# Block products of a Toeplitz filter: three triangular products per unit rewritten as five smaller ones with differences

### What does this kernel compute?

```python
def _stu_conv(phi, u, n):          # causal convolution of u with K = 16 filters
    ...
    U_plus = irfft(Vf[None, :, :, None] * Uf_p[:, :, None, :], n=n, axis=1)[:, :sl]
    U_minus = irfft(Vf[None, :, :, None] * Uf_m[:, :, None, :], n=n, axis=1)[:, :sl]
    ...
def _compute_spectral(u, sigma, phi, Mpp, Mpm):
    U_plus, U_minus = _stu_conv(phi, u, PADDED_SL)
    out = einsum('btkd,k,kde->bte', U_plus, s, Mpp)
    out = out + einsum('btkd,k,kde->bte', U_minus, s, Mpm)
```

### Which lines change?

Output blocks 1 and 2 are built from shared products. The call with input block u0 is made on two runs of 136 columns, 256 columns apart (one call), which gives h0 u0 and h2 u0; h0 u2 is added onto the second run. A second bank receives h1's columns times u1 of 136 columns, and 128 columns of the strips' differences (h1 - h0) times (u0 - u1). VectorE adds: output block 1 is the first bank's block 0 plus the second bank's product plus the difference product, output block 2 is its first bank's run plus the second bank's product. So a unit has calls of 272, 136, 136 and 128 columns. Every unit is now moved by ScalarE (two runs of 136) and then by three VectorE additions. The differences of strips (HDE, HDO) and of inputs (UTD) are made by VectorE, the first two strip differences in the normalisation ahead of the third block, the other six between units. Three pairs of banks rotate instead of six banks.

```diff
+        HDE = arena[:, 4 * T:4 * T + NK * P].rearrange("p (k t) -> p k t", k=NK)
+        HDO = arena[:, 4 * T + NK * P:4 * T + NK * (2 * P + 1)].rearrange("p (k t) -> p k t", k=NK)
+        UTD = TMP[:, 64 * C:64 * C + 2 * P].rearrange("p (c m) -> p c m", c=2)
...
+        def spans(ap, step):
+            return bass.AP(ap.tensor, ap.offset, [ap.ap[0], [step, 2], [1, QE]])
...
-            for u in range(0, 64, 2):
-                a.wait_ge(s["u_done"], u + 1)
+            for u in range(64):
+                a.wait_ge(s["u_first"], u + 1)
...
-                a.activation(UEV[:, u % 8, :], bank(u % 6), ACT.Copy).then_inc(s["uev_act"], 1)
+                a.activation(spans(UEV[:, u % 8, :], 2 * P), spans(PS[:, 2 * (u % 3), :], QE), ACT.Copy).then_inc(s["uev_act"], 1)
...
-            norm(2, X, lambda h: half(XN, h))
+            def strip_step(g, odd):
+                k = slice(4 * g, 4 * g + 4)
+                if odd:
+                    ins = v.tensor_tensor(HDO[:, k, :], HO[:, k, P:2 * P + 1], HO[:, k, 0:P + 1], ALU.subtract)
+                else:
+                    ins = v.tensor_tensor(HDE[:, k, :], HE[:, k, P:2 * P], HE[:, k, 0:P], ALU.subtract)
+                ins.then_inc(s["strip_diff"], 1)
+
+            def first_strips():
+                v.wait_ge(s["strip_in"], 32)
+                strip_step(0, 0)
+                strip_step(0, 1)
+
+            norm(2, X, lambda h: half(XN, h), None, first_strips)
...
+            v.tensor_tensor(UTD[:, 0, :], UT[:, 0, :], UT[:, 1, :], ALU.subtract).then_inc(s["ut_diff"], 1)
...
+            v.tensor_tensor(UTD[:, 1, :], UT[:, 4, :], UT[:, 5, :], ALU.subtract).then_inc(s["ut_diff"], 1)
-            for u in range(1, 64, 2):
+            for u in range(64):
+                y, low = UEV[:, u % 8, :], PS[:, 2 * (u % 3) + 1, :]
                 v.wait_ge(s["u_done"], u + 1)
-                if u >= 8:
-                    v.wait_ge(s["mix_done"], u // 4 - 1)
-                v.tensor_copy(UEV[:, u % 8, :], bank(u % 6)).then_inc(s["uev_dve"], 1)
+                v.wait_ge(s["uev_act"], u + 1)
+                v.tensor_tensor(y[:, P:2 * P], low[:, 0:P], y[:, 0:P], ALU.add).then_inc(s["uev_sum"], 1)
+                v.tensor_tensor(y[:, 2 * P:NPH], low[:, 0:QE], y[:, 2 * P:NPH], ALU.add).then_inc(s["uev_sum"], 1)
+                v.wait_ge(s["uev_sum"], 2 * u + 1)
+                v.tensor_tensor(y[:, P:2 * P], low[:, QE:QE + P], y[:, P:2 * P], ALU.add).then_inc(s["uev_dve"], 1)
+                if u % 16 in (4, 8) and u < 48:
+                    strip_step(u // 16 + 1, u % 16 // 8)
...
-                if u >= 6:
-                    t.wait_ge(s["uev_act" if u % 2 == 0 else "uev_dve"], (u - 6) // 2 + 1)
-                for i in range(3):
-                    n = NPH - P * i
...
+                if u >= 3:
+                    t.wait_ge(s["uev_act"], u - 2)
+                for kk in range(4):
+                    at = strips[:, 4 * g + kk, shift:]
+                    mm(spans(PS[32 * kk:32 * kk + 32, high, :], QE), UT[:, 4 * c, q], spans(at, 2 * P), True, False)
+                for kk in range(4):
+                    at = strips[:, 4 * g + kk, shift:shift + QE]
+                    last = mm(PS[32 * kk:32 * kk + 32, high, QE:2 * QE], UT[:, 4 * c + 2, q], at, False, False)
+                last.then_inc(s["u_first"], 1)
+                if u >= 3:
+                    t.wait_ge(s["uev_dve"], u - 2)
+                for kk in range(4):
+                    at = strips[:, 4 * g + kk, P + shift:P + shift + QE]
+                    mm(PS[32 * kk:32 * kk + 32, low, 0:QE], UT[:, 4 * c + 1, q], at, True, False)
...
+                for kk in range(4):
+                    at = steps[:, 4 * g + kk, shift:shift + P]
+                    last = mm(PS[32 * kk:32 * kk + 32, low, QE:QE + P], UTD[:, c, q], at, False, False)
                 last.then_inc(s["u_done"], 1)
...
-                t.wait_ge(s["uev_act"], 2 * grp + 2)
-                t.wait_ge(s["uev_dve"], 2 * grp + 2)
+                t.wait_ge(s["uev_dve"], 4 * grp + 4)
```

More of the change, by code:

```diff
@@ L46 @@
 LE, LO = NPH + 127, NPH + 128
+QE = NPH - 2 * P
 MAGIC = 12582912.0
@@ L227, in build @@
             "wmx_part wmx_rows wmx_row wmx_bc q_sc q_chain cq_chain cq_done x2_ready q_xin cc_done cv_relu cv_q x3_ready x3_sum "
-            "wexp w_fill w_soft u_mixed w_chain sg_ready d_chain d_ready taps_in stacked g_scaled g_made g_out ends_zero ends_in lags_in ut_done ut_act ut_dve u_plain u_done uev_act uev_dve mix_done y_ready stored"
+            "wexp w_fill w_soft u_mixed w_chain sg_ready d_chain d_ready taps_in stacked g_scaled g_made g_out ends_zero ends_in lags_in ut_done ut_act ut_dve ut_diff strip_diff u_plain u_first u_done uev_act uev_sum uev_dve mix_done y_ready stored"
         ).split()}
@@ L996, in _ @@
             norm(3, X1, lambda h: URV[:, 1023 - h * HT:1023 - (h + 1) * HT:-1], None, summed)
+            v.wait_ge(s["x3_sum"], 1)
+            v.wait_ge(s["ut_act"], 1)
+            v.tensor_tensor(UTD[:, 0, :], UT[:, 0, :], UT[:, 1, :], ALU.subtract).then_inc(s["ut_diff"], 1)
             v.wait_ge(s["ut_done"], 2)
             v.tensor_copy(UT[:, 4:7, :], PS[:, 5, 0:3 * P].rearrange("p (i m) -> p i m", i=3)).then_inc(s["ut_dve"], 1)
-            for u in range(1, 64, 2):
+            v.wait_ge(s["ut_dve"], 1)
+            v.tensor_tensor(UTD[:, 1, :], UT[:, 4, :], UT[:, 5, :], ALU.subtract).then_inc(s["ut_diff"], 1)
+            for u in range(64):
+                y, low = UEV[:, u % 8, :], PS[:, 2 * (u % 3) + 1, :]
                 v.wait_ge(s["u_done"], u + 1)
-                if u >= 8:
-                    v.wait_ge(s["mix_done"], u // 4 - 1)
-                v.tensor_copy(UEV[:, u % 8, :], bank(u % 6)).then_inc(s["uev_dve"], 1)
+                v.wait_ge(s["uev_act"], u + 1)
[5 more added lines that the diff above has]
+                    strip_step(u // 16 + 1, u % 16 // 8)
                 if SCALED[0] <= u < SCALED[1] and (u - SCALED[0]) % SCALED[2] == 0:
@@ L1399, in filtered @@
                 c = a2 ^ odd
-                if u == 4:
-                    t.wait_ge(s["ut_dve"], 1)
-                if u >= 6:
-                    t.wait_ge(s["uev_act" if u % 2 == 0 else "uev_dve"], (u - 6) // 2 + 1)
-                for i in range(3):
-                    n = NPH - P * i
[L1406 to L1413, removed]
+                q = slice(32 * b, 32 * b + 32)
+                high, low = 2 * (u % 3), 2 * (u % 3) + 1
+                strips, shift = (HO, a2) if odd else (HE, 0)
+                steps = HDO if odd else HDE
+                if u == 2:
+                    t.wait_ge(s["ut_dve"], 1)
+                if u >= 3:
[12 more added lines that the diff above has]
+                    mm(PS[32 * kk:32 * kk + 32, low, 0:QE], UT[:, 4 * c + 1, q], at, True, False)
+                if b == 0 and a2 == 0:
+                    t.wait_ge(s["strip_diff"], 2 * g + odd + 1)
+                if u in (0, 4):
+                    t.wait_ge(s["ut_diff"], u // 4 + 1)
+                for kk in range(4):
+                    at = steps[:, 4 * g + kk, shift:shift + P]
+                    last = mm(PS[32 * kk:32 * kk + 32, low, QE:QE + P], UTD[:, c, q], at, False, False)
                 last.then_inc(s["u_done"], 1)
```

### What does the profiler show before the change?

The page is one execution under the profiler, slowest core; times in us unless marked ns, Lnnn a source line. Parts: engine busy times, 40 slices in busy tenths (PEclk is TensorE's granted clock), DMA queues, the critical chain, the costliest instruction groups (busy, mean ns, idle before and its releaser), DMA issues.

```text
span 363.0 us, 10721 instructions
## 1 busy us (share of the span) xinstructions
PE 346.6 (95%) x4689; PEld 208.2 (57%) x4689; DVE 218.1 (60%) x337; ACT 178.9 (49%) x182; POOL 22.6 (6%) x48
## 2 busy tenths in 40 slices
PE   8899999999999999899999998698999999999996
PEld 7436447744333335655673343384767777787873
DVE  2698999999999995454934795346422221111112
ACT  2871997878887952264827774503211111111111
POOL 5483000000000002000000000000000000000000
PEclk9999999999999999999969999969999999999999
DMA  5602800000000005400000000000140000000001
GB/s 172 223 21 57 326 13 2 2 3 2 2 2 0 2 2 206 165 5 15 1 2 2 1 3 2 7 0 0 29 110 4 4 2 4 2 4 4 2 4 46
DMA packets 12238, 13.13 MB, mean 36 GB/s; under 512 B 6027, under 2 KB 10909, under 8 KB 12185
## 3 DMA queue, kind: packets, MB, share of 16 engines
q1 hardware_dynamic: 11208, 9.17, 8.4%
q0 software_dynamic: 832, 3.00, 2.4%
q10 hardware_dynamic: 144, 0.20, 0.2%
HBM read 10.73 MB, written 0.40 MB: 31 GB/s over the span
## 4 chain that ended last, share of the span: by engine, by line
PE 64%; DVE 25%; issue 3%; ACT 2%; DMA 1%; SPq 0%; DVEq 0%; ACTq 0%
PE PS L1025 64%; DVE pool_ L848 17%; DVE pool_ L665 1%; DMA W1R<-in_fwa 1%; DVE pool_ L958 1%; DVE pool_ L845 1%; DVE pool_ L662 1%; ACT TMP L433 1%; DVE RSC L619 0%; DVE CW L783 0%; DVE CW L786 0%; DVE X L862 0%; DVE TMP L860 0%; DVE H L734 0%; DVE H L738 0%
## 5 line engine op out<-in xcount | busy, mean ns | idle before, releaser
L1025 PE MATMUL PS<-pool_,CON 128*32 128x392 f32 (+2 forms) x1320 | 111.4, 493 | 0.7 <-ACT pool_ L516 0.2
L1025 PEld LDWEIGHTS PS<-pool_,CON 128*32 128x32 f32 (+1 forms) x1320 | 48.9, 110 | 60.9 <-issue 43.8
L464 ACT ACTIVATE pool_<-TMP,WA 128x3136 f32<-128x3136 f32 x26 | 75.4, 2926 | 11.0 <-PE PS L1025 10.8
L848 DVE TENSOR_SCALAR pool_<-TMP,WA 128x3136 f32<-128x3136 f32 x44 | 79.4, 1844 | 0.1
L1003 DVE COPY pool_<-PS 128x392 f32<-128x392 f32 x32 | 18.1, 566 | 77.6 <-PE PS L1025 77.6
L565 ACT ACTIVATE pool_<-PS 128x392 f32<-128x392 f32 x32 | 15.9, 498 | 78.0 <-PE PS L1025 78.0
L1025 PE MATMUL PS<-HE,WS 128*32 128x392 f32 (+2 forms) x768 | 44.6, 386 | 0.2 <-ACT WS L557 0.2
L1025 PE MATMUL PS<-pool_,WS 128*32 128x392 f32 (+2 forms) x768 | 44.6, 385 | 0.0
L1025 PEld LDWEIGHTS PS<-pool_,WS 128*32 128x32 f32 x768 | 31.3, 109 | 12.2 <-issue 4.6
L1025 PEld LDWEIGHTS PS<-HE,WS 128*32 128x32 f32 x768 | 31.0, 110 | 12.8 <-issue 5.6
L1025 PE MATMUL PS<-CON 128*128 128x196 f32 (+1 forms) x142 | 29.9, 354 | 0.5 <-DVE QZ L652 0.5
(11 more groups left out here) (247 smaller groups left out, 334.7 us busy)
## 6 DMA issues: line engine op xcount, KB each, us to landing
pool_<-in_pho SPq DMA_DIRECT2D x1, 3144.0 KB, 11.8
HE<-in_phe SPq DMA_DIRECT2D x1, 3136.0 KB, 11.6
QZ<-CW SPq DMA_DIRECT2D x12, 98.0 KB, 2.2
CW<-in_cw POOLq DMA_DIRECT2D x2, 576.0 KB, 4.8
CON<-in_con POOLq DMA_DIRECT2D x1, 732.5 KB, 5.0
out_y<-Y SPq DMA_DIRECT2D x1, 392.0 KB, 2.4
CQ<-in_ws SPq DMA_DIRECT2D x16, 9.0 KB
MPP<-in_mpp POOLq DMA_DIRECT2D x1, 256.0 KB, 3.0
```

The source lines that it names most:

```text
L464: a.activation(unit, window(n // CQ), ACT.Abs, bias=WA2[:, n:n + 1], scale=-1.0).then_inc(s["act_unit"], 1)
L848: v.tensor_scalar(unit, window(n // CQ), WA2[:, n:n + 1], None, ALU.max).then_inc(s["dve_unit"], 1)
L1025: return t.matmul(out_, lhsT, rhs, start=start, stop=stop, skip_group_check=True)
```

### What were the times without the change?

| what | value |
|---|---|
| time, median of 3 runs | 361.57 us (360.65 to 362.1) |
| profiled execution, its own time | 364.84 us |
| profiled execution, span | 363.0 us, mean granted TensorE clock 0.98 |
| TensorE (PE) busy | 346.6 us, 95% of the span |
| VectorE (DVE) busy | 218.1 us, 60% |
| ScalarE (ACT) busy | 178.9 us, 49% |
| last stage, TensorE piece of the chain | 98.81 us, from 259.83 us |

### What happened to the run time?

The kernel now needs 3.5% less time.

The changed kernel takes 349.66 us (median of 4 runs, 347.51 to 351.44) against 361.84 us for the kernel before in the same comparison. The ratio is 0.9654 with a 95% interval of 0.9577 to 0.9732: about 12 us faster.

A forecast was written before the change was run, and what follows sets the result against it. The prediction took TensorE to set the pace in the last stage. From 361.57 us it took off 10.9 us for fewer columns and added 0.4 us at the end: about 351.0 us, between 348.0 and 356.0.

The forecast's parts named there:

- fewer columns through TensorE: Last stage, paced by TensorE: a unit goes from 792 to 672 columns, taking 10.9 us off the path.
- The price of a column: TensorE in the last stage: 1.335 us a unit for 792 columns, so 1.69 ns a column.
- The allowance for the fourth set of calls: Each last-stage unit: 0.03 us, an estimate, for four sets of calls instead of three and a two-run moving pattern.
- The term of the sum: Last stage: 64 units, each going from 1.335 to 1.165 us, take 10.9 us off the path.
- VectorE would not become the pacer: Last stage: three additions with their waits take about 1.0 us a unit, under the new unit of 1.165 us.
- the danger that additions at a full copy's price would bring about 372 us: Rival, last stage: additions at 0.57 us each need some 1.7 us a unit, VectorE paces; chance of slower 0.05.
- The strip differences in the earlier normalisation: Two differences on VectorE, about 0.65 us each, run in the 3.3 us in which it waited there.
- The tail: End of the last stage: last mixing waits for about 1.0 us of additions, not a 0.57 us copy; 0.4 us more.

### Why was the prediction right?

**The cause: fewer columns through TensorE.** TensorE paced the last stage before and after, and the change takes 120 of 792 columns out of each of the stage's 64 units (four filters on one image). A unit went from 1.335 to 1.143 us; 64 x 0.192 = 12.3 us, and the stage's TensorE work from first product to last is 12.2 us shorter (99.81 to 87.59 us). With only the 120 columns put back, so that the first call of a unit covered all 392 columns, and all else of the change kept, the kernel took 362.5 us, level with the kernel before (ratio 1.0017, 0.9985 to 1.0049). The columns are the whole gain.

**The price of a column: right.** The forecast took 1.69 ns a column from the spacing of two copies in the trace before. Putting 120 columns back cost 1.68 ns each. The Trainium skill, page "FP8 and Floating Point Precision", section "TensorE Precision Notes", says that a true float32 product takes four passes through the array; at 2.4 GHz that is an estimate of 1.67 ns a column. The trace agrees with it.

**The allowance for the fourth set of calls: too large.** The forecast allowed 0.03 us a unit for a fourth set of calls (a set is one call for each of a unit's four filters) and for the moving pattern of two runs. At the rate before (1.335 us for 792 columns) 672 columns are 1.133 us, and a unit took 1.143 us, so it was 0.01 us. The term of the sum was 10.9 us and measured 12.3 us.

**VectorE would not become the pacer: right, with more room than assumed.** The forecast gave the three additions 1.0 us a unit. Each lasts 0.28 to 0.29 us, as forecast, but they start 0.21 us apart and overlap, so the three take 0.70 us. With two further additions a unit the next unit still came 1.15 us later and the kernel took 350.72 us, so the danger that additions at a full copy's price would bring about 372 us was not near.

**The strip differences in the earlier normalisation: right.** They took 0.63 and 0.68 us there, and VectorE's wait ahead of the next product shrank from 2.12 to 1.00 us; it still waited for TensorE. The other six ran between the units of the last stage, where TensorE did not wait for them.

**The tail: too large.** After the last unit TensorE must wait for its sums before it makes the last mixing, the short products that combine a group of four units. For that the forecast charged 0.4 us more, for additions of 1.0 us instead of a copy of 0.57 us. From the end of TensorE's products for the last unit to the last mixing it was 0.76 us before (357.96 to 358.72) and 0.87 us after (344.40 to 345.27): 0.1 us. The additions overlap and take 0.70 us, and in both kernels TensorE meanwhile makes the mixing of the group before (until 358.64 and 345.08 us), so it stood still for only 0.1 us before and 0.2 us after. With both corrections the sum is 361.57 - 12.3 + 0.1, or 349.4 us; 349.66 us was measured, the forecast was 351.0 us. Both terms missed on the same side, so nothing cancelled.

**What the forecast did not see: how much the joined call matters.** It held that columns alone count and that a set of calls is nearly free. The first call of a unit takes two runs of 136 columns at once. With it split into two calls, at the same 672 columns, the kernel took 355.2 us, 5.5 us more. The stage grew by 5.1 us; 4.1 us of it fell on seven units in which TensorE's work broke off, each time at a border of 256 of its instructions, and 1.0 us on the other 56 intervals from unit to unit. With 792 columns the same split cost 0.4 us in the stage and left no gaps. So the joined call keeps 5.5 us of the gain: at the pace of 672 columns a fifth set of calls broke the stream, at the pace of 792 it did not.

### What carries over to other kernels?

Where TensorE works without a break, price an algebraic rewrite by its columns, at the rate that the spacing of two equal steps shows in the trace, and check that the engine that takes over the additions stays below the new pace; take its cost from the distance of starts, not from durations. Count the instructions as well: a rewrite that cuts columns by making more calls asks for instructions faster, and joining two runs of columns in one call saves instructions at the same number of columns.

### What did the runs show of the hardware that was not expected?

VectorE's additions of 128 columns, one operand in PSUM, last 0.28 to 0.29 us each and start 0.21 us apart. The third, which waits for the first, keeps that spacing too: it starts 0.41 us after the first, which is over by then.

TensorE's work broke up when a unit had 80 weight loads and products in 1.155 us (20 calls, two of each a call), with seven gaps of 0.1 to 1.0 us, 2.9 us in all. All seven lie at borders of 256 of TensorE's recorded instructions, and each ended 2.4 to 2.9 us after a 16 KB instruction transfer had started. At the same count in 1.35 us there was none. At 64 in 1.143 us there was none in the changed kernel, and one of 0.12 us with two more additions on VectorE, again at such a border, counted from the start of the program. The Trainium skill, page "Runtime: NRT & Kernel Launch", section "Instruction fetch mechanics", says that each engine's instructions are streamed in 16 KiB blocks of 256 and that this is hidden behind the rate of issue. The trace shows blocks of that size, 25 of them in the stage with the gaps. There the stream was, by the places of the gaps, not hidden at a median of 3.6 us a block; at 4.0 us it was, but for that one gap. No limit follows from this, since single blocks came 3.4 us apart without a gap.
